# A recommendation tower with three interaction layers: other pair tiles, replicas made by ScalarE, factors in PSUM, unrolled code

### What does this kernel compute?

```python
B, F0, D = (256, 39, 16)      # B is 2048 in this kernel
LAYER_SIZES = [128, 128, 128]
...
x0 = inputs; xk = inputs
for idx, (W, b) in enumerate(params):
    z = jnp.einsum('bhd,bkd,hks->bsd', x0, xk, W) + b[None, :, None]
    z = jax.nn.relu(z)
    if idx != n_layers - 1:
        half = z.shape[1] // 2
        xk = z[:, :half, :]
        direct.append(z[:, half:, :])
    else:
        direct.append(z)
logit = jnp.sum(jnp.concatenate(direct, axis=1), axis=-1)
...
h = jnp.concatenate([z, dense_ctx], axis=1)
h = jnp.maximum(h @ W_top1 + b_top1, 0.0)
h = jnp.maximum(h @ W_top2 + b_top2, 0.0)
y = h @ W_top3
```

### Which lines change?

Pair tiles of layers 1 and 2 become 2 fields x 64 layer rows. ScalarE writes the 64 hidden rows from the sums' bank twice into a PSUM bank (`y`), with no trip through DRAM, and copies layer 0's fixed factor to PSUM (`x0`). Embedding rows are loaded by DMA into 64 partitions each. A chunk of layers 1 and 2 has five tiles: one full, two whose low parts GpSimd makes, and two whose products VectorE writes into PSUM (`pp`) and whose low parts it makes itself. Layer 0 is no longer split. Two columns are in flight in 11 steps a slot, with the order layer 0, layer 2 of the column before, layer 1. Adding up of the dimensions now works on 512 elements, and layers 0 and 1 share one sum. All code is unrolled.

```diff
-HG, KG = 5, 4
-NB0 = 7
-STEPS = 20
-RING = 5
...
+CHUNKS = [(0, 0, 3, 0, 0), (0, 3, 2, 0, 0), (0, 5, 2, 0, 0)]
+CHUNKS += [(2, 5 * c, 1, 2, 2) for c in range(4)]
+CHUNKS += [(1, 5 * c, 1, 2, 2) for c in range(4)]
+STEPS = len(CHUNKS)
...
+RING_S, RING_H, RING_L = 3, 3, 2
...
+            def load_x(g, c):
...
+                for a in range(2):
+                    n = 4 if c == 3 and a == 1 else 5
+                    of = bass.AP(tensor=rows.tensor, offset=rows[10 * c + a:10 * c + a + 1].offset,
+                                 ap=[[0, HALF], [2 * D * 128, n], [1, C]])
+                    sp.dma_start(to[a * HALF:(a + 1) * HALF, 0:n], of).then_inc(ready, 16)
...
+            def read_hidden(layer, g):
...
+                for a in range(2):
+                    ins = nc.scalar.activation(y[k][a * HALF:(a + 1) * HALF], bank[rows], ACT.Relu,
+                                               bias=bias[rows, layer:layer + 1])
+                ins.then_inc(hidden[k], 1)
...
+            def copy_x0(g):
...
+                nc.scalar.activation(x0[:], x_rep[:], ACT.Copy).then_inc(x0_ready, 1)
+
+            def high_parts(t):
+                _, _, nf, np_, nd = CHUNKS[t % STEPS]
...
+                if np_:
+                    act.wait_ge(mult_s, chunks(t))
+                    nc.scalar.activation(high[:, k % RING_H, 0:np_], prod[:, k % RING_S, nf:nf + np_],
+                                         ACT.Copy).then_inc(high_p, 1)
+                if nd:
+                    act.wait_ge(mult_d, d_chunks(t))
+                    nc.scalar.activation(high[:, k % RING_H, np_:np_ + nd], pp[:, 0:nd],
+                                         ACT.Copy).then_inc(high_d, 1)
...
+            def operands(t, i, n):
+
+                layer, first, _, _, _ = CHUNKS[t % STEPS]
+                g = column(t)
                 if layer == 0:
...
+                    return x_rot[:, first + i:first + i + n], x0[:].unsqueeze(1).to_broadcast([128, n, C])
+                return (x_tiles(g, first // 5)[:, i:i + n], y[layer][:].unsqueeze(1).to_broadcast([128, n, C]))
...
+            def multiply(t):
...
+                    if c == 0:
+                        dve.wait_ge(hidden[layer], g + 1)
+
+                if k >= RING_S:
+                    dve.wait_ge(contracted, k + 1 - RING_S)
+                a, b = operands(t, 0, nf + np_)
+                nc.vector.tensor_tensor(prod[:, k % RING_S, 0:nf + np_], a, b, ALU.mult).then_inc(mult_s, 1)
+
+            def multiply_d(t):
...
+                nc.vector.tensor_tensor(pp[:, 0:nd], a, b, ALU.mult).then_inc(mult_d, 1)
+
+            def low_part(t):
...
+                nc.vector.tensor_tensor(low[:, k % RING_L, np_:np_ + nd], pp[:, 0:nd],
+                                        high[:, k % RING_H, np_:np_ + nd].bitcast(FP32), ALU.subtract).then_inc(low_d, 1)
...
+            for t in range(END):
+                if has_chunk(t):
+                    multiply(t)
+                if has_chunk(t - 1) and CHUNKS[(t - 1) % STEPS][4]:
+                    low_part(t - 1)
+                if has_chunk(t) and CHUNKS[t % STEPS][4]:
+                    multiply_d(t)
```

More of the change, by code:

```diff
@@ L83 @@
 X_WRITES = 4
[L86 to L98, removed]
-def has_chunk(t):
[L103 to L109, removed]
@@ L112, in replica @@
[L112 to L135, removed]
@@ L138, in column_of @@
[L138 to L167, removed]
-    return None
@@ L171, in sides @@
[L171 to L193, removed]
@@ L196, in wait @@
[L196 to L202, removed]
+X_AT = (-2 * STEPS + 7, -2 * STEPS + 9)
+TOP_AT = (5 * STEPS + 2, 5 * STEPS + 5, 5 * STEPS + 8, 6 * STEPS + 1, 6 * STEPS + 4)
+SIDE_LAG = 2
+END = SLOTS * STEPS + 3 * STEPS
+SPLIT = {n: [first + nf + i for layer, first, nf, np_, nd in sorted(CHUNKS) if layer == n for i in range(np_ + nd)]
+         for n in range(3)}
@@ new lines, with column, counted @@
+FULL = {n: [first + i for layer, first, nf, np_, nd in sorted(CHUNKS) if layer == n for i in range(nf)]
+        for n in range(3)}
+def has_chunk(t):
+    late = CHUNKS[t % STEPS][0] == 2
+    return 0 <= t and late <= t // STEPS < SLOTS + late
+def column(t):
+    return t // STEPS - (CHUNKS[t % STEPS][0] == 2)
+def counted(events):
+    out, n = [], 0
+    for t in range(END):
+        n += bool(events(t))
+        out.append(n)
+    return lambda t: out[min(t, END - 1)] if t >= 0 else 0
+chunks = counted(has_chunk)
@@ new lines, with layer_at, instance @@
+d_chunks = counted(lambda t: has_chunk(t) and CHUNKS[t % STEPS][4])
+p_chunks = counted(lambda t: has_chunk(t) and CHUNKS[t % STEPS][3])
+def layer_at(t, steps):
+    for layer, at in steps.items():
+        if at is None:
+            continue
+        begin = t - at
+        if begin % STEPS == 0 and has_chunk(begin + FIRST[layer]):
+            return layer, column(begin + FIRST[layer])
+    return None
+directs = counted(lambda t: layer_at(t, DIRECT_AT))
+def instance(layer, g):
+    t = (g + (layer == 2)) * STEPS + LAST[layer]
+    return sum(has_chunk(s) for s in range(t + 1) if s % STEPS in LAST.values()) - 1
@@ new lines, with side_count, lookup_steps @@
+SIDES = sorted([(4 * STEPS * n + at, "x", n, i) for n in range(BT) for i, at in enumerate(X_AT) if n > 0]
+               + [(4 * STEPS * n + at, "top", n, i) for n in range(BT) for i, at in enumerate(TOP_AT)])
+SIDE_OF = {s[0]: (place + 3, *s[1:]) for place, s in enumerate(SIDES)}
+assert len(SIDE_OF) == len(SIDES)
+def side_count(kind, n, i):
+    if kind == "x" and n == 0:
+        return i + 1
+    return next(place for place, *rest in SIDE_OF.values() if rest == [kind, n, i])
+def lookup_steps(n):
+    begin, end = 4 * STEPS * n + X_AT[1] - 4 * STEPS + 5, 4 * STEPS * n + X_AT[0] - 3
+    begin = max(begin, 2)
+    return [begin + f * (end - begin) // F0 for f in range(F0)]
@@ L203, in build @@
+LOOKUPS = {}
+for _n in range(1, BT):
+    for _f, _t in enumerate(lookup_steps(_n)):
+        LOOKUPS.setdefault(_t, []).append((_n, _f))
+def build(nc, ids, tables, dense_t, w0a, w0b, w1, w2, biases, wt1, wt1d, wt2, wt3, bt1, bt2,
           ident_dram, out):
@@ L273, in build @@
         gathered = sem("gathered")
+        ident_in = sem("ident_in")
+        w0_in = sem("w0_in")
+        weights_in = sem("weights_in")
+        pads = sem("pads")
+        high_weights = sem("high_weights")
+        low_weights = sem("low_weights")
         x_out = sem("x_out")
-        rot_in = [sem(f"rot_in{i}") for i in range(FIRST[1])]
         rep_in = sem("rep_in")
-        pads = sem("pads")
+        rot_in = [sem(f"rot_in{i}") for i in range(3)]
+        xa_in = [[sem(f"xa_in{b}{c}") for c in range(2)] for b in range(2)]
@@ L278, in build @@
+        xs_in = [sem(f"xs_in{c}") for c in range(2)]
+        x0_ready = sem("x0_ready")
         dense_in = sem("dense_in")
[L279 to L283, removed]
-        contracted = sem("contracted")
+        mult_s = sem("mult_s")
+        mult_d = sem("mult_d")
+        high_p = sem("high_p")
+        high_d = sem("high_d")
+        low_p = sem("low_p")
@@ L289, in build, with x_tiles @@
[L289 to L292, removed]
         y_free = sem("y_free")
         block = ctx.enter_context(nc.Block())
[L297 to L307, removed]
+        def x_tiles(g, c):
+            return xs[:, 5 * c - 10:5 * c - 5] if c > 1 else xa[:, g % 2, 5 * c:5 * c + 5]
@@ L345, in x_replicas_12 @@
-            def x_replicas_12(it, q):
-                for hg in range(HG):
-                    rows = scratch_x[8 * hg:8 * hg + 8, (q + 1) * C:(q + 2) * C].unsqueeze(0).to_broadcast([16, 8, C])
-                    sp.dma_start(x_rep[:, (q + 1) % 4, hg], rows).then_inc(rep_in, 16)
-            def columns_before(it, q, behind):
-                n = it * 4 + (q - behind)
-                return None if isinstance(it, int) and not 0 <= n < SLOTS else n
-            def xk_to_scratch(it, q, layer):
-                if columns_before(it, q, layer) is None:
-                    return
-                other = q * STEPS + FIRST[2] if layer == 0 else (q + 1) * STEPS + FIRST[1]
-                wait(sp, copied, count(replicas, it, other))
-                if not replica(absolute(it, other)):
-                    sp.wait_ge(layer_read, count(sums, it, q * STEPS + SUM_STEP[layer]))
-                half = slice(HALF, S) if layer == 0 else slice(0, HALF)
-                sp.dma_start(scratch_k[layer], r[layer][half]).then_inc(xk_out[layer], 16)
@@ L370, in xk_replica @@
-            def xk_replica(it, q, layer, kg):
-                n = columns_before(it, q, layer + 1)
-                if n is None:
-                    return
-                if kg == 0:
-                    sp.wait_ge(xk_out[layer], n * 16 + 16)
-                else:
-                    before = FIRST[1] if layer == 1 else FIRST[2] - STEPS
-                    wait(sp, copied, count(replicas, it, q * STEPS + before + 2 * kg))
-                rows = scratch_k[layer][16 * kg:16 * kg + 16].unsqueeze(1).to_broadcast([16, 8, C])
```

(220 more changed lines are left out.)

505 lines of the change are left out of this document (171 added, 334 removed).

### What does the profiler show before the change?

How to read it: one execution, slowest core, us unless ns; L and a number is a source line. 1 busy time by engine, 2 the same in 40 slices (tenths; PEclk the granted TensorE clock), 3 DMA queues, 4 the chain that set the end, 5 groups by cost and what they waited for, 6 DMA issues and landing times.

```text
span 3060.3 us, 35227 instructions
## 1 busy us (share of the span) xinstructions
PE 2601.9 (85%) x8656; PEld 1544.4 (50%) x8656; DVE 2778.8 (91%) x1955; ACT 1446.5 (47%) x2158; POOL 2492.1 (81%) x2116
## 2 busy tenths in 40 slices
PE   0688888889888888888888888898888888888998
PEld 0355555545455455554545555454554555545565
DVE  2589989899898989989899898998989999898996
ACT  1344445445454445444454454454544454544554
POOL 5888888788888878888788887887878888886775
PEclk9799999999999999999999999999999999999999
DMA  4746365454565455464553654545645555644541
GB/s 122 170 115 146 85 147 133 109 136 109 132 136 123 115 129 128 114 152 113 118 139 92 147 135 110 133 101 130 147 109 120 126 127 125 139 114 130 147 105 31
DMA packets 239650, 377.93 MB, mean 123 GB/s; under 512 B 36529, under 2 KB 64194, under 8 KB 239298
## 3 DMA queue, kind: packets, MB, share of 16 engines
q1 hardware_dynamic: 219554, 371.88, 46.7%
q0 software_dynamic: 19968, 5.15, 5.1%
q10 hardware_dynamic: 32, 0.01, 0.0%
HBM read 352.25 MB, written 24.65 MB: 123 GB/s over the span
## 4 chain that ended last, share of the span: by engine, by line
POOL 44%; issue 27%; DVE 19%; PE 4%; DMA 3%; SPq 1%; ACT 1%; DVEq 1%; POOLq 1%; ACTq 0%
POOL prod_l L469 22%; DVE prod L640 16%; POOL emb L458 16%; POOL half_sum L482 3%; DVE prod_l L652 3%; DMA xk_rep<-scratch_k 2%; POOL dim_sum L488 2%; PE z L736 1%; PE z L754 1%; POOL acc L491 1%; PE z L746 1%; PE z L747 1%; ACT prod_h L598 1%; SPq L343 0%; DMA scratch_k<-r 0%
## 5 line engine op out<-in xcount | busy, mean ns | idle before, releaser
L469 POOL TENSOR_TENSOR prod_l<-prod,prod_h 128x512 fp32r<-128x512 f32 x960 | 1388.1, 1457 | 388.3 <-ACT prod_h L598 382.4
L598 ACT ACTIVATE prod_h<-prod 128x512 fp32r<-128x512 f32 (+1 forms) x1280 | 1051.5, 822 | 1351.1 <-DVE prod L640 1321.9
L640 DVE TENSOR_TENSOR prod<-x_rep,rep 128x1536 f32<-128x1536 f32 (+1 forms) x1024 | 1477.9, 1477 | 30.3 <-PE z L754 24.8
L652 DVE TENSOR_TENSOR prod_l<-prod,prod_h 128x512 fp32r<-128x512 f32 (+1 forms) x640 | 915.4, 1430 | 127.1 <-ACT prod_h L598 127.0
L458 POOL DMA_INDIRECT emb<-in_tbl,ids_sb x624 | 750.9, 1203 | 133.8 <-issue 109.5
L746 PE MATMUL z<-prod_h,w2h 128*128 128x512 f32 x832 | 515.0, 619 | 74.5 <-ACT prod_h L598 74.5
L736 PE MATMUL z<-prod,w1f 128*128 128x512 f32 x1024 | 524.3, 593 | 2.4 <-DVE prod L640 2.4
L640 DVE TENSOR_TENSOR prod<-x_rep,x_rot 128x1024 f32<-128x1024 f32 (+1 forms) x256 | 440.7, 1777 | 87.0 <-DMA x_rot<-scratch 58.1
L746 PE MATMUL z<-prod_h,w1h 128*128 128x512 f32 x768 | 491.9, 641 | 0.0
L736 PE MATMUL z<-prod,w2f 128*128 128x512 f32 x896 | 466.2, 602 | 3.2 <-DVE prod L640 3.2
L754 PE MATMUL z<-prod_l,w2h 128*128 128x512 f32 x832 | 305.4, 430 | 117.9 <-DVE prod_l L652 98.7
(11 more groups left out here) (43 smaller groups left out, 1742.6 us busy)
## 6 DMA issues: line engine op xcount, KB each, us to landing
xk_rep<-scratch_k SPq DMA_DIRECT2D x512, 256.0 KB, 7.4
x_rot<-scratch SPq DMA_DIRECT2D x448, 234.0 KB
x_rep<-scratch SPq DMA_DIRECT2D x320, 256.0 KB, 7.5
scratch_k<-r SPq DMA_DIRECT2D x128, 128.0 KB, 2.3
x_rep<-scratch SPq DMA_DIRECT2D x64, 234.0 KB
emb<-in_tbl,ids_sb POOLq DMA_INDIRECT x624
scratch<-x_t SPq DMA_DIRECT2D x16, 256.0 KB, 2.4
prod<-in_w SPq DMA_DIRECT2D x2, 1280.0 KB, 9.3
```

The source lines that it names most:

```text
L469: nc.gpsimd.tensor_tensor(prod_l[:, j % RING, n], prod[:, j % RING, n], prod_h[:, j % RING, n].bitcast(FP32), ALU.subtract).then_inc(low_p ...
L598: nc.scalar.activation(prod_h[:, j % RING, 0:ns], prod[:, j % RING, 0:ns], ACT.Copy).then_inc(rounded, 1)
L640: nc.vector.tensor_tensor(dst, a, b, ALU.mult).then_inc(multiplied, 1)
L652: nc.vector.tensor_tensor(prod_l[:, j % RING, 0:n], prod[:, j % RING, 0:n], prod_h[:, j % RING, 0:n].bitcast(FP32), ALU.subtract).then_inc ...
```

### How fast was the old version?

| | before |
|---|---|
| median time | 3060.78 us |
| profiled execution, its own span | 3060.3 us |
| VectorE (DVE) busy | 2778.8 us (91%), 1955 instructions |
| TensorE (PE) busy | 2601.9 us (85%), 8656 instructions |
| GpSimd (POOL) busy | 2492.1 us (81%), 2116 instructions |
| ScalarE (ACT) busy | 1446.5 us (47%), 2158 instructions |
| lookups on GpSimd | 624 of 1203 ns, 750.9 us |
| chain that ended last | POOL 44%, issue 27%, DVE 19%, PE 4%, DMA 3% |
| DMA | 377.93 MB, mean 123 GB/s |

### Did it help?

Slower: a run takes 7.3% more time than it did.

The changed kernel takes 3283.11 us (median of 4 runs, 3277.5 to 3289.75) beside 3059.53 us (median of 4) for the kernel before: 1.0725 times as long, 95% interval 1.0702 to 1.0748. The profiled execution is 3288.0 us.

A forecast was written before the change was run, and what follows sets the result against it. VectorE was taken to bound the kernel before; after, three balanced engines with stalls give 40 us a column. 65 us of start, 64 x 40 us and 35 us of tail make 2660 us, range 2550 to 2850.

The forecast's parts named there:

- VectorE's work: VectorE per column: 4.2 us for layer 0 and 33.3 us for the rest, 37.5 us in all.
- The forecast's 6 us: VectorE's claimed saving per column: 37.5 us after, against 43.4 us busy before.
- The other engines: GpSimd and TensorE stand close to VectorE: 37 us and 36.4 us a column; with stalls a column is 40 us.
- The stall that the forecast named: First layer-2 product waits for TensorE's read of the first layer-0 product, behind the last layer-1 chunk: 1.5 us.
- The three engines: Balanced per column: VectorE 37.5 us, GpSimd 37 us, TensorE 36.4 us; with rings of 3, 3 and 2, stalls come.
- A GpSimd low part: Beside a multiply with a PSUM factor, 1.28 us each; 16 of them make 20.5 us a column.
- its lookups: GpSimd's lookups, some 14 us of its 37 us a column.
- The DMA: Embedding loads: about 7 MB a column instead of 5.8, for which some 260 GB/s at full use is enough.
- The price: DMA rate at full use: some 260 GB/s, from 371.88 MB filling 46.7% of the engines' time.
- The yardstick: DMA judged by about 7 MB a column at some 260 GB/s, called enough.
- The way to slower: DMA replicas at 150 GB/s: a column takes 47 us, the kernel about 3110 us; slower overall given 0.10.

### Why was the prediction wrong?

The forecast was 2660 us, and the kernel took 3283.11 us. The main cause of the measured outcome is the late arrival of the second half of the embedding rows (`xs`), whose one buffer is loaded behind the first half for the next column (`xa`): VectorE waits 694.4 us for it, 10.9 us in each column. With only the order of two loads in the queue turned, so that `xs` of the present column goes ahead of `xa` of the next, the kernel took 2796.01 us; with loads that cover all 128 partitions and read an own address each, in the old order, 2665.22 us. Either alone wins back most of the 623 us by which the forecast was missed.

- **VectorE's work, right.** The forecast had 37.5 us a column, from 1.74 us for three tiles and 1.21 us for two with a PSUM factor. The trace has 1.75, 1.22 and 1.23 us, also for low parts and for products written to PSUM, and 37.7 us a column. VectorE became 440.7 us less busy, 6.9 us a column. The forecast's 6 us compared a busy time (43.4 us) with a sum of durations (37.5 us); by durations it is 44.9 to 37.7 us.
- **The other engines, right in the total.** With the transfers out of the way (all 128 partitions, own addresses) the kernel took 2665.22 us and a column 39.8 us, from 40 us forecast. The stall that the forecast named, the first layer-2 product waiting until TensorE has read the first layer-0 product, is there: 1.3 us a column, put at 1.5 us. The three engines are less balanced than was said, so part of the match is luck. In that run TensorE is busy 38.1 us a column (36.4 forecast), VectorE 36.4, and GpSimd 32.1 (37 forecast), and the chain that ended last is TensorE 56%, VectorE 18%, GpSimd 14%. A GpSimd low part was put at 1.28 us and has 1.287 us in the changed kernel, but its lookups, some 14 us a column in the forecast, are 9.3 us and 2.7 us of idle time before them: one takes 954 ns where it took 1203.
- **The DMA, wrong.** The step that failed is the sentence that the DMA, at some 260 GB/s at full use, is enough for about 7 MB a column. Two things in it were wrong, the price and the yardstick.
- **The price.** 260 GB/s is the mean of the kernel before (371.88 MB in 46.7% of the time), for transfers of another kind. The same sum gives 209 GB/s for the changed kernel (462.91 MB in 67.3% of 3288.0 us), and 316 GB/s with both changes of the loads (471.30 MB in 56.0% of 2663.4 us). Two things hold the new loads. Each row is read 64 times at one address: with own addresses alone the windows at full share (5 us long, from 200 to 2500 us, share 0.99 or more) have a median of 211 GB/s instead of 199, `xs` lands after 16.4 us instead of 19.2, and the kernel took 3085.01 us. Each load reaches half of the partitions: with all 128 alone such windows spread from 125 to 370 GB/s, and the kernel took 3223.21 us. With both the median is 367 GB/s, and the time 2665.22 us. The Trainium skill, SBUF — State Buffer, section on the DMA port swizzle, says that partitions 0 to 63 reach 8 of 16 ports, at 27.2 GB/s each: 218 GB/s. The rate with own addresses agrees in the main: eight in ten windows at full share lie between 190 and 217 GB/s, though 10 of 212 lie above 218, up to 235.
- **The yardstick.** 7 MB at 260 GB/s was weighed against the whole column. Even 209 GB/s passes that test: 7 MB take 34 us of the 40 us. But `xs` has one buffer, which is free for three steps (12 us), and its 2.5 MB are issued behind 4.3 MB for the next column. The same transfers in another order saved 487 us; a quarter fewer bytes (339 of 463 MB) in the old order saved 478 us. The Trainium skill, DMA: Bandwidth & Descriptors, section Queues, rings and completion order, says that each DMA engine consumes a queue's descriptors in order. The trace agrees: a load of 128 KB behind `xa` landed after 10.0 us, and after 3.0 us ahead of it.
- **The way to slower was named, its mechanism in part.** The forecast had 3110 us if the replicas came at 150 GB/s all through a column. They did not: the DMA moved 147 GB/s between 76 and 3200 us with its idle stretches counted, but 199 GB/s in the median window at full share, and the kernel took 3283.11 us. So replicas did come slower than supposed, but a column took 49.7 us because of when they came, and that 3110 us lies within 6% of the time is partly luck. The 64 reads of one address were seen and given no price of their own, and the buffer's window was not laid beside the queue.

Of the growth of 227.7 us between the two profiled executions, 668.4 us are more idle time of VectorE and 440.7 us less busy time. Not tried was a second buffer of `xs`, nor the turned order together with the faster loads. All variants but the turned order load other data than the kernel needs, so they show what holds the loads and are no version of the kernel; the turned order is one.

### What carries over to other kernels?

Before trusting a mean DMA share, take the one buffer with the shortest window between its release and its use, and count the bytes that stand before its load in the queue; issue what is wanted first ahead of what is wanted a slot later. Price a transfer by a transfer of the same shape: here loads with one source row for 64 destinations went at another rate than the mean of the kernel before. Where a change makes the engines faster and adds bytes, redo the DMA's sum for the window, not for the span.

### What did the runs show of the hardware?

- Own source addresses and all 128 partitions pay in full only together: 198 us and 60 us alone, 618 us at once. The DMA's busy share says nothing of its rate: at a share near 1.03 it moved 166 GB/s in the kernel after and 370 GB/s with both.
- Many reads of one row are not slow each time. With 128 reads of each row, windows at full share moved from 125 to 370 GB/s; which loads are the slow ones no run here shows.
- A VectorE product with one factor in PSUM takes nearly the same time into PSUM as into SBUF: 1229 ns for two tiles into `pp` (PSUM), 1214 ns into `prod` (SBUF). With no VectorE instruction left that reads both factors from SBUF, GpSimd's low part went from 1457 to 1287 ns; that the two hang together was not tried alone.
- TensorE's granted clock falls with the stalls. In the kernel after TensorE did nothing for 8.25 us up to 1510.30 us, while VectorE waited for `xs` until 1507.35 us. The clock was 0.50 (the 1.2 GHz level) from 1508 to 1512 us, and 1.00 again (2.4 GHz) from 1516 us. The two passes of a full tile took 1.91 us at 1511.32 us, and 1.02 us at 1516.81 us:

```profile
1508.00:1512.00 4.00, 1.70 (x3) 1.16 (x4) 3.47 (x3) 1.52 (x2) 1.66 (x2) 0.50 0.73 129
...
1510.30 1.22 PE L634 MATMUL z<-low,w1h 128*128 128x512 f32 x2 [8.25 <-DVE low L538]
...
1511.32 1.91 PE L618 MATMUL z<-prod,w1f 128*128 128x512 f32 x2
...
1516.81 1.02 PE L618 MATMUL z<-prod,w1f 128*128 128x512 f32 x2
```

  Over the execution the clock was 0.898, and 0.978 with both changes of the loads: a late load also makes the work behind it slower.
- The unrolled code was not tried alone, but no cost of it shows: the two instruction queues of the page moved 1.75 MB in 0.3% of the DMA engines' time.
